# Layer 0 scores of a two-layer cross-attention kernel: stacked high and low halves in 128 rows, or in two tiles of 64 rows

## The chip, the cores and the metric

The kernel runs on the 8 cores of one Trainium2 chip, each core by itself: no core waits for another. Time is the device time of the slowest core, in microseconds (us).

## The reference

Two sequences of 512 tokens with 256 channels pass through two layers. Each layer adds a gated cross-attention over 1024 context positions and then a gated feed-forward part. The part that the change touches is the attention of layer 0: 16 heads of 16 channels.

```python
# layer 0: N_HEADS = 16, KEY_SIZE = 16, query: the normalised x, key and value: the context
q = proj(query, wq, bq)
k = proj(key, wk, bk)
v = proj(value, wv, bv)
scores = jnp.einsum('bhqd,bhkd->bhqk', q, k) / np.sqrt(KEY_SIZE)
scores = jnp.where(mask[:, None, :, :], scores, -1000000000.0)
attn = jax.nn.softmax(scores, axis=-1)
x = jnp.einsum('bhqk,bhkd->bhqd', attn, v)
```

Behind it come a feed-forward part with ternary weights, in layer 1 an attention of 16 heads of 64 channels with an added bias, and a feed-forward part with 4-bit quantised weights.

## The kernel before, in words

Each core has 128 queries (one tile of one sequence) and all 1024 keys of its sequence. The program for each engine is written out by hand, with semaphores between them; nothing is reordered by a scheduler.

To keep the accuracy of float32 with fast matmuls (fp32r), keys and queries are split into a high part, rounded to fp32r, and a low part, the rest. A product is then high times high, high times low and low times high (in layer 0 low times low comes along).

Layer 0 works on 8 pairs of heads, `PAIRS`. A pair's keys are 32 channels (two heads of 16). The projected keys lie in `k0_hi` and `k0_lo`, 128 channels in 128 partitions, in two chunks `c`, each of two halves of 512 keys. ScalarE makes the high part of each half out of PSUM (`high_keys0`, semaphore `k0hi`), VectorE the low part (`low_keys0`, `k0lo`). SyncE then moves them with DMAs into `k0`, where each pair has 128 partitions: high, low, high, low, 32 rows each, all 1024 keys (L357 to L368). That is four DMAs of 128 KB a pair and 32 in all; `K0S[p]` counts those of pair `p`. Behind them on SyncE's queue stand the loads of `wo0` and `wk1`, then a wait for all the key DMAs, and then the loads of `wq1`, `wv1` and `fside`.

The queries of a pair stand in `q0` four times over: rows 0 to 63 hold the high part and rows 64 to 127 the low part. `h` is the head of the pair; the column `side_sb[:, h]` has zeros in the 16 channels of the other head, and the scale of a quarter. ScalarE makes the high parts in all rows (`high_queries0`), VectorE the low parts of the first four pairs (`low_queries0`, L1200), GpSimd those of the last four (L427 to L440). So one matmul of 128 rows over 512 keys gives the sum of all four products, and a head's scores are two matmuls, one for each half of the keys (`scores0`, L581 to L593). Each half goes to its own PSUM bank of `ps_s[:, t % 2]`.

For each head `t` the order on TensorE is: scores of head `t + 3`, eight transpositions of the probabilities of head `t` (`turn_probs`, L549, full-size 128x128), and, from head 4 on, two key chunks' worth of the values' matmuls of the group of four heads before (`weigh_values`, L659, tiles with 32 columns). After a group's last chunk, the spread reciprocals are transposed (L664, full-size). The scores of head `t` wait until VectorE has read those of head `t - 2` (`max`). VectorE takes the row maximum of each head (L1121), copies a part of the transposed probabilities out of PSUM (L1141) and makes reciprocals (L1128); ScalarE takes the exponential and copies the rest; GpSimd spreads reciprocals (L451) between splits of layer 1's weights (L409, L411). In layer 0, heads 1 to 3 have projections of values around them (L521).

In layer 1, `scores1` (L595 to L609) works with 64 rows: the two heads of a pair lie in rows 0 to 63 and 64 to 127, and their matmuls alternate between the two.

Of the kernel before, what the change touches and what calls it, by code (L numbers as in the profile page):

```python
# [17 lines left out]
P = 128  # L18
# [92 lines left out]
def build(nc, x, ctxT, mask, fside, rows, cols, wq0, wk0, wv0, wo0, w_tern, wq1, wk1, wv1, wp1, w_ff, ident, out):  # L111
    loads = dict(x=x, ctxT=ctxT, mask=mask, fside=fside, cols=cols, wq0=wq0, wk0=wk0, wv0=wv0, wo0=wo0,
                 w_tern=w_tern, wq1=wq1, wk1=wk1, wv1=wv1, wp1=wp1, ident=ident)
    with ExitStack() as st:
# [84 lines left out]
        with ExitStack() as here:  # L199
            pt0 = sb("pt0", [P, 2, L0.side, KC, P], stack=here)  # L200
            k0 = sb("k0", [P, PAIRS, SK], F32R, here)
            v0 = sb("v0", [P, KC, HEADS, L0.width], stack=here)
            q0 = sb("q0", [P, 2, PAIRS, P], F32R, here)
# [138 lines left out]
        def _(sp):  # L342
# [16 lines left out]
            for c in range(DC):  # L359
                sp.wait_ge(G["k0hi"], 2 * c + 2)  # L360
                for i in range(P // w):
                    p = c * (P // w) + i
                    for part, src in enumerate((k0_hi, k0_lo)):
                        if part == 1:
                            sp.wait_ge(G["k0lo"], 2 * c + 2)
                        for at in (part * w, (part + 2) * w):
                            sp.dma_start(k0[at:at + w, p, :].bitcast(F32),  # L367
                                         src[i * w:(i + 1) * w, c, :].bitcast(F32)).then_inc(K0S[p], 16)  # L368
# [21 lines left out]
        def _(pool):  # L390
# [36 lines left out]
            low, scaled = slice(P // 2, P), q0_raw[P // 2:P, 0:512]  # L427
# [3 lines left out]
            for h in range(2):  # L431
# [3 lines left out]
                q = q0[low, h, 4:8, :].rearrange("p n q -> p (n q)")  # L435
                pool.tensor_scalar(scaled, q0_raw[low, 512:1024], side_sb[low, h:h + 1], 0.0, ALU.mult, ALU.add
                                   ).then_inc(G["q0scaled"], 1)
                pool.wait_ge(G["q0scaled"], h + 1)
                pool.tensor_tensor(q, scaled, q.bitcast(F32), ALU.subtract).then_inc(G["q0lo"], 1)
# [57 lines left out]
        def _(pe):  # L497
# [84 lines left out]
            def scores0(t):  # L582
# [7 lines left out]
                for half in range(2):  # L590
                    cols = slice(half * 512, (half + 1) * 512)
                    mm = pe.matmul(ps_s[:, t % 2, cols], q0[:, h, p, :], k0[:, p, cols], start=True, stop=True)  # L592
# [280 lines left out]
        def _(act):  # L873
# [39 lines left out]
            def high_queries0(half):  # L913
                act.wait_ge(G["q0raw"], half + 1)
                for h in range(2):
                    act.activation(q0[:, h, 4 * half:4 * half + 4, :].rearrange("p n q -> p (n q)"),
# [158 lines left out]
        def _(dve):  # L1075
# [124 lines left out]
            def low_queries0(h):  # L1200
                low = slice(P // 2, P)
                dve.wait_ge(G["q0hi"], h + 1)
                q = q0[low, h, 0:4, :].rearrange("p n q -> p (n q)")
                dve.scalar_tensor_tensor(out=q, in0=q0_raw[low, 0:512], scalar=side_sb[low, h:h + 1],
                                         in1=q.bitcast(F32), op0=ALU.mult, op1=ALU.subtract
                                         ).then_inc(G["q0lo"], 1)
# [353 lines left out]
```

## Time and profile before

| what | us |
|---|---|
| median of 3 runs | 193.44 (192.84 to 194.69) |
| profiled execution, its own time | 193.55 |
| its span on the slowest core, core 0 | 191.8 |
| spans of all cores | 188.5 to 191.8 |
| TensorE matmuls busy (1649) | 176.4, 92% of the span |
| TensorE weight loads busy (1650) | 143.9, 75% |
| VectorE busy | 142.4, 74% |
| ScalarE busy | 120.8, 63% |
| GpSimd busy | 59.7, 31% |
| DMA, all queues | 15.68 MB |
| key DMAs into `k0` (L367) | 32 of 128 KB, 2.4 from issue to landing |

The span runs from the first to the last instruction of the slowest core; the rest of the time lies around it. A busy TensorE isn't at its peak, as its matmuls are pipelined and their ends are modelled: the distance between the starts of two matmuls says more than the duration of one. In rows of the timeline, "x2" joins instructions of one kind that follow each other, and the second number is from the start of the first to the end of the last. Each of the values' fp32 matmuls (L659) has two records in the trace. In brackets stands how long the engine was idle before, and what ended that.

### The profile page before, as it was taken

What the parts mean: (1) busy time and instruction counts of PE and PEld (TensorE: products, weight loads), DVE (VectorE), ACT (ScalarE), POOL (GpSimd) and SP (SyncE); (2) the same over time, 40 slices, a digit from 0 to 9 for tenths busy, and PEclk for the clock granted to TensorE, in tenths of its full rate; (3) what the DMA queues carried; (4) which work ended last, traced back from release to release, by engine and by line L of the source; (5) the groups of instructions that cost most, each with busy time, mean ns of one, the idle gap of its engine ahead of it and who ended that gap; (6) DMA issues with size and microseconds to landing.
All of it is one profiled execution on the core that took longest, in us unless ns stands there. A gap on an engine that the chain in (4) does not pass through costs nothing.

```text
span 191.8 us, 4217 instructions; the slowest of 8 cores (188.5 to 191.8 us)
## 1 busy us (share of the span) xinstructions
PE 176.4 (92%) x1649; PEld 143.9 (75%) x1650; DVE 142.4 (74%) x314; ACT 120.8 (63%) x212; POOL 59.7 (31%) x70
## 2 busy tenths in 40 slices
PE   7298989999999999999999999999999989987783
PEld 7045977777777789888887888878788878884672
DVE  3136799979899897884869788757678896384993
ACT  5253769998976056379465766757467796086330
POOL 8017580000867920000004622435233464200000
PEclk9858999999999999999999999999999999999999
DMA  6992768859969400000000000000005000000000
GB/s 131 197 235 55 176 154 192 197 134 365 415 224 311 200 3 0 0 0 0 5 3 2 0 0 3 0 0 5 0 0 217 5 2 3 0 3 0 3 0 27
DMA packets 5251, 15.68 MB, mean 82 GB/s; under 512 B 1008, under 2 KB 2032, under 8 KB 4336
## 3 DMA queue, kind: packets, MB, share of 16 engines
q1 hardware_dynamic: 4800, 15.21, 27.5%
q8 instruction: 13, 0.21, 0.5%
q10 hardware_dynamic: 432, 0.20, 0.5%
q14 instruction: 6, 0.05, 0.1%
HBM read 11.09 MB, written 0.13 MB: 59 GB/s over the span
## 4 chain that ended last, share of the span: by engine, by line
PE 56%; DVE 16%; SPq 11%; DMA 8%; issue 4%; POOL 2%; ACT 2%; DVEq 0%; POOLq 0%; ACTq 0%
SPq L367 10%; PE ps_t L549 8%; PE ps_j L532 7%; PE ps_t L543 7%; PE ps_o L659 7%; PE ps_s L608 7%; DMA t_ctxT<-ctxT_dram 4%; DMA t_wk<-wk_dram 4%; PE ps_s L532 3%; PE ps_s L705 3%; PE ps_j L543 2%; PE ps_t L800 2%; PE ps_s L825 2%; PE ps_o L532 2%; PE ps_o L543 2%
## 5 line engine op out<-in xcount | busy, mean ns | idle before, releaser
L885 ACT ACTIVATE t_probs<-t_probs,t_negmax 128x1024 f32<-128x1024 f32 x32 | 37.0, 1155 | 8.3 <-DVE t_negmax L1121 8.2
L897 ACT ACTIVATE t_pt<-ps_t 128x512 f32<-128x512 f32 x43 | 24.0, 597 | 12.1 <-PE ps_t L549 12.0
L549 PE MATMUL ps_t<-t_ident,t_probs 128*128 128x128 f32 x216 | 29.9, 276 | 0.8 <-DVE t_pt L1141 0.8
L549 PEld LDWEIGHTS ps_t<-t_ident,t_probs 128*128 128x128 f32 x216 | 24.3, 140 | 6.7 <-issue 3.1
L659 PE MATMUL ps_o<-t_pt,t_v 128*64 128x128 f32 (+1 forms) x416 | 23.1, 279 | 0.9 <-DVE t_attn L1155 0.9
L1121 DVE CUSTOM_DVE_ANT_0 t_probs<-ps_s,t_mask_bias 128x1024 f32<-128x1024 f32 x16 | 19.4, 1219 | 2.3 <-PE ps_s L592 2.2
L659 PEld LDWEIGHTS ps_o<-t_pt,t_v 128*64 128x64 f32 (+1 forms) x416 | 16.5, 124 | 5.3 <-issue 4.2
L478 POOL TENSOR_TENSOR t_w_fp<-t_w_fp,t_wblk 128x512 bf16<-128x512 bf16 x12 | 12.7, 1058 | 24.7 <-DVE t_w_fp L1374 24.7
L1121 DVE CUSTOM_DVE_ANT_0 t_probs<-ps_s,t_fside 128x1024 f32<-128x1024 f32 x16 | 19.4, 1214 | 0.4 <-PE ps_s L608 0.4
L451 POOL TENSOR_SCALAR t_rec_wide<-t_rec 128x128 f32<-128x128 f32 x12 | 4.0, 336 | 44.1 <-DVE t_rec L1132 27.8
L721 PE MATMUL ps_t<-t_clock 128*128 128x128 bf16 x214 | 14.5, 235 | 2.8 <-POOL t_clock L391 1.0
L721 PEld LDWEIGHTS ps_t<-t_clock 128*128 128x128 bf16 x214 | 13.7, 106 | 3.3 <-issue 1.1
L1377 DVE SCALAR_TENSOR_TENSOR t_w_raw<-t_w_square,t_w_raw 128x512 f32<-128x512 bf16 x12 | 11.0, 914 | 4.6 <-ACT t_w_square L1028 4.5
L1222 DVE TENSOR_TENSOR t_k_lo<-ps_j,t_k_hi 128x512 fp32r<-128x512 f32 x10 | 6.8, 684 | 10.0 <-ACT t_k_hi L976 10.0
L474 POOL TENSOR_TENSOR t_w_raw<-t_w_raw,t_wblk 128x512 f32<-128x512 f32 x12 | 13.2, 1105 | 1.7 <-DVE t_wblk L1352 1.7
L592 PE MATMUL ps_s<-t_k,t_q 128*128 128x512 f32 x32 | 11.0, 430 | 0.7 <-DVE t_k_lo L1216 0.7
L543 PE MATMUL ps_t<-t_wv_hi,t_ctx_hi 128*128 128x256 f32 x36 | 11.0, 306 | 0.0
L543 PE MATMUL ps_t<-t_wv_lo,t_ctx_hi 128*128 128x256 f32 x36 | 10.2, 282 | 0.0
L705 PE MATMUL ps_s<-t_ctxT,t_wk 128*128 128x512 f32 x8 | 6.7, 959 | 3.8 <-DMA t_ctxT<-ctxT_dram 3.8
L543 PE MATMUL ps_t<-t_wv_hi,t_ctx_lo 128*128 128x256 f32 x36 | 10.2, 282 | 0.0
L976 ACT ACTIVATE t_k_hi<-ps_j 128x512 fp32r<-128x512 f32 x10 | 6.0, 598 | 6.6 <-PE ps_j L532 6.6
L1381 DVE SCALAR_TENSOR_TENSOR t_w_fp<-t_w_square,t_w_raw 128x512 bf16<-128x512 bf16 x12 | 9.0, 753 | 0.4
(247 smaller groups left out, 432.8 us busy)
## 6 DMA issues: line engine op xcount, KB each, us to landing
t_w_raw<-w_ff_dram SPq DMA_DIRECT2D x3, 1024.0 KB, 9.2
t_k<-t_k_hi SPq DMA_DIRECT2D x16, 128.0 KB, 2.4
t_k<-t_k_lo SPq DMA_DIRECT2D x16, 128.0 KB, 2.4
t_wk<-wk_dram SPq DMA_DIRECT2D x1, 1024.0 KB, 7.6
t_wq<-wq_dram SPq DMA_DIRECT2D x1, 1024.0 KB, 6.3
t_wv<-wv_dram SPq DMA_DIRECT2D x1, 1024.0 KB, 9.7
t_wp<-wp_dram SPq DMA_DIRECT2D x1, 1024.0 KB, 6.0
t_ctxT<-ctxT_dram SPq DMA_DIRECT2D x2, 256.0 KB, 6.2
```

The lines of the kernel that those rows point to most:

```text
L367: sp.dma_start(k0[at:at + w, p, :].bitcast(F32), src[i * w:(i + 1) * w, c, :].bitcast(F32)).then_inc(K0S[p], 16)
L474: pool.tensor_tensor(w, w, spread(sub_blocks(3, i), SUB), ALU.mult).then_inc(G["wover"], 1)
L478: pool.tensor_tensor(blocks(sub(w_fp4, i)), blocks(sub(w_fp4, i)), spread(sub_blocks(2, i), SUB), ALU.mult).then_inc(G["wfp4"], 1)
L532: mm = pe.matmul(bank[:, cols], w, k, start=(n == 0), stop=(n == len(terms) - 1))
L543: mm = pe.matmul(bank[:, i * D:(i + 1) * D], k, w, start=(n == 0), stop=(n == len(terms) - 1))
L549: mm = pe.transpose(bank[:, i * P:(i + 1) * P], piece, eye)
L608: mm = pe.matmul(ps_s[:, h, cols], q[rows, p, :], k[rows, slot, cols], start=(i == 0), stop=(i == len(terms) - 1))
L659: mm = pe.matmul(weighed[j * w:(j + 1) * w, :], values, pt[:, g % 2, j, c, :], start=(c == 0), stop=(c == KC - 1), skip_group_check=True)
L721: pe.matmul(bank, clock[:, :], clock[:, :], start=True, stop=True)
L885: act.activation(probs[:, t % NB, :], probs[:, t % NB, :], ACT.Exp, scale=-1.0, bias=negmax[:, n, t:t + 1], accum_out=den[:, n, t:t + 1]). ...
L897: act.activation(pt[:, g % 2, t % L.side, chunks, :].rearrange("p c q -> p (c q)"), turn_bank(L, t, half)[0], ACT.Copy).then_inc(s["copyac ...
L1121: dve.tensor_tensor_reduce(out=probs[:, t % NB, :], in0=ps_s[:, t % 2, :], in1=mask_bias[:, :] if L is L0 else fside_sb[:, :], scale=-1.0, ...
```

## The change

`k0` has half the columns: a pair's 128 partitions now hold high and low for the first 512 keys in rows 0 to 63, and high and low for the last 512 keys in rows 64 to 127. There are still four DMAs a pair, each of 32 rows and 512 keys, 64 KB. Each waits for the half that it moves. The queries have two tiles, `q0_hi` and `q0_lo`, each with the same values in all four row groups, so that the low part is made in 128 partitions in place of 64. A head's scores are four matmuls of 64 rows: high queries on each half, then low queries on each half, added in the same bank. Sizes and places of all later tiles in memory stay the same (`behind_q0_lo` is never used).

```diff
--- before.py
+++ after.py
@@ -198,9 +198,11 @@
 
         with ExitStack() as here:
             pt0 = sb("pt0", [P, 2, L0.side, KC, P], stack=here)
-            k0 = sb("k0", [P, PAIRS, SK], F32R, here)
+            k0 = sb("k0", [P, PAIRS, SK // 2], F32R, here)
+            q0_lo = sb("q0_lo", [P, 2, PAIRS, P], F32R, here)
+            sb("behind_q0_lo", [P, 2 * PAIRS * P], stack=here)
             v0 = sb("v0", [P, KC, HEADS, L0.width], stack=here)
-            q0 = sb("q0", [P, 2, PAIRS, P], F32R, here)
+            q0_hi = sb("q0_hi", [P, 2, PAIRS, P], F32R, here)
             tern_in = sb("w_tern", [P, DC, D], I32, here)
             with ExitStack() as inner:
                 wv0_sb = sb("wv0", [P, DC, D], stack=inner)
@@ -357,15 +359,15 @@
 
             w = 2 * DIM0
             for c in range(DC):
-                sp.wait_ge(G["k0hi"], 2 * c + 2)
                 for i in range(P // w):
                     p = c * (P // w) + i
-                    for part, src in enumerate((k0_hi, k0_lo)):
-                        if part == 1:
-                            sp.wait_ge(G["k0lo"], 2 * c + 2)
-                        for at in (part * w, (part + 2) * w):
+                    for half in range(2):
+                        for part, (src, made) in enumerate(((k0_hi, "k0hi"), (k0_lo, "k0lo"))):
+                            sp.wait_ge(G[made], 2 * c + half + 1)
+                            at = 2 * w * half + w * part
                             sp.dma_start(k0[at:at + w, p, :].bitcast(F32),
-                                         src[i * w:(i + 1) * w, c, :].bitcast(F32)).then_inc(K0S[p], 16)
+                                         src[i * w:(i + 1) * w, c, half * 512:(half + 1) * 512].bitcast(F32)
+                                         ).then_inc(K0S[p], 16)
             load("wo0")
 
             load("wk1")
@@ -424,7 +426,7 @@
                                ).then_inc(G["maskbias"], 1)
 
 
-            low, scaled = slice(P // 2, P), q0_raw[P // 2:P, 0:512]
+            scaled = q0_raw[:, 0:512]
             pool.wait_ge(LD["cols"], 16)
             pool.wait_ge(G["q0lo"], 2)
             pool.wait_ge(G["maskbias"], 1)
@@ -432,11 +434,11 @@
                 pool.wait_ge(G["q0hi"], 3 + h)
                 if h:
                     pool.wait_ge(G["q0lo"], 3)
-                q = q0[low, h, 4:8, :].rearrange("p n q -> p (n q)")
-                pool.tensor_scalar(scaled, q0_raw[low, 512:1024], side_sb[low, h:h + 1], 0.0, ALU.mult, ALU.add
+                hi, lo = (q[:, h, 4:8, :].rearrange("p n q -> p (n q)") for q in (q0_hi, q0_lo))
+                pool.tensor_scalar(scaled, q0_raw[:, 512:1024], side_sb[:, h:h + 1], 0.0, ALU.mult, ALU.add
                                    ).then_inc(G["q0scaled"], 1)
                 pool.wait_ge(G["q0scaled"], h + 1)
-                pool.tensor_tensor(q, scaled, q.bitcast(F32), ALU.subtract).then_inc(G["q0lo"], 1)
+                pool.tensor_tensor(lo, scaled, hi.bitcast(F32), ALU.subtract).then_inc(G["q0lo"], 1)
 
             pool.wait_ge(G["q0lo"], 4)
 
@@ -587,9 +589,11 @@
                     pe.wait_ge(G["k0lo"], 2 * t + 2)
                 pe.wait_ge(K0S[p], 64)
                 pe.wait_ge(G["q0lo"], 1 + h + 2 * (p // 4))
-                for half in range(2):
-                    cols = slice(half * 512, (half + 1) * 512)
-                    mm = pe.matmul(ps_s[:, t % 2, cols], q0[:, h, p, :], k0[:, p, cols], start=True, stop=True)
+                for part, q in enumerate((q0_hi, q0_lo)):
+                    for half in range(2):
+                        rows = slice(half * P // 2, (half + 1) * P // 2)
+                        mm = pe.matmul(ps_s[:, t % 2, half * 512:(half + 1) * 512], q[rows, h, p, :], k0[rows, p, :],
+                                       start=(part == 0), stop=(part == 1))
                 mm.then_inc(s["scores"], 1)
 
             def scores1(p):
@@ -913,7 +917,7 @@
             def high_queries0(half):
                 act.wait_ge(G["q0raw"], half + 1)
                 for h in range(2):
-                    act.activation(q0[:, h, 4 * half:4 * half + 4, :].rearrange("p n q -> p (n q)"),
+                    act.activation(q0_hi[:, h, 4 * half:4 * half + 4, :].rearrange("p n q -> p (n q)"),
                                    q0_raw[:, half * 512:(half + 1) * 512], ACT.Copy, scale=side_sb[:, h:h + 1]
                                    ).then_inc(G["q0hi"], 1)
 
@@ -1198,11 +1202,10 @@
                                   ).then_inc(G["q0raw"], 1)
 
             def low_queries0(h):
-                low = slice(P // 2, P)
                 dve.wait_ge(G["q0hi"], h + 1)
-                q = q0[low, h, 0:4, :].rearrange("p n q -> p (n q)")
-                dve.scalar_tensor_tensor(out=q, in0=q0_raw[low, 0:512], scalar=side_sb[low, h:h + 1],
-                                         in1=q.bitcast(F32), op0=ALU.mult, op1=ALU.subtract
+                hi, lo = (q[:, h, 0:4, :].rearrange("p n q -> p (n q)") for q in (q0_hi, q0_lo))
+                dve.scalar_tensor_tensor(out=lo, in0=q0_raw[:, 0:512], scalar=side_sb[:, h:h + 1],
+                                         in1=hi.bitcast(F32), op0=ALU.mult, op1=ALU.subtract
                                          ).then_inc(G["q0lo"], 1)
 
             def take_values0(tp):
```

On TensorE, in the middle of layer 0, this is the order before, from the values' matmuls (L659) of one head to those of the second head behind it:

```order
L659 MATMUL ps_o<-t_pt,t_v 32x128 x8
L592 MATMUL ps_s<-t_k,t_q 128x512 x2
L549 MATMUL ps_t<-t_ident,t_probs 128x128 x8
L659 MATMUL ps_o<-t_pt,t_v 32x128 x8
L664 MATMUL ps_o<-t_ident,t_rec_wide 128x128
L592 MATMUL ps_s<-t_k,t_q 128x512 x2
L549 MATMUL ps_j<-t_ident,t_probs 128x128 x4
L549 MATMUL ps_t<-t_ident,t_probs 128x128 x4
L659 MATMUL ps_o<-t_pt,t_v 32x128 x8
```

The same place after (line numbers have moved: L663 is L659, L551 is L549, L668 is L664, L595 is L592):

```order
L663 MATMUL ps_o<-t_pt,t_v 32x128 x8
L595 MATMUL ps_s<-t_k,t_q_hi 128x512 x2
L595 MATMUL ps_s<-t_k,t_q_lo 128x512 x2
L551 MATMUL ps_t<-t_ident,t_probs 128x128 x8
L663 MATMUL ps_o<-t_pt,t_v 32x128 x8
L668 MATMUL ps_o<-t_ident,t_rec_wide 128x128
L595 MATMUL ps_s<-t_k,t_q_hi 128x512 x2
L595 MATMUL ps_s<-t_k,t_q_lo 128x512 x2
L551 MATMUL ps_j<-t_ident,t_probs 128x128 x4
L551 MATMUL ps_t<-t_ident,t_probs 128x128 x4
```

One row of two matmuls has become two rows of two, and nothing else has moved. The printed 128x512 is the output; that each now reads 64 rows stands in the diff.

SyncE's queue at the first key DMAs, before:

```order
L367 DMA t_k<-t_k_hi 32x1024 [waits s_k0hi]
L367 DMA t_k<-t_k_hi 32x1024
L367 DMA t_k<-t_k_lo 32x1024 [waits s_k0lo]
L367 DMA t_k<-t_k_lo 32x1024
L367 DMA t_k<-t_k_hi 32x1024 x2
L367 DMA t_k<-t_k_lo 32x1024 [waits s_k0lo]
```

And after:

```order
L368 DMA t_k<-t_k_hi 32x512 [waits s_k0hi]
L368 DMA t_k<-t_k_lo 32x512 [waits s_k0lo]
L368 DMA t_k<-t_k_hi 32x512 [waits s_k0hi]
L368 DMA t_k<-t_k_lo 32x512 [waits s_k0lo]
L368 DMA t_k<-t_k_hi 32x512 [waits s_k0hi]
L368 DMA t_k<-t_k_lo 32x512 [waits s_k0lo]
```

Each DMA moves half as many keys, high and low alternate, and each has a wait of its own. The first two now go by the first half alone.

## Rows read from the trace of the kernel before

**Rows 1.** Cores: span and mean granted clock of the slowest core

```profile
core 0: 191.8 us, clock 0.982
```

**Rows 2.** The page, part 4: the chain's shares by line

```profile
SPq L367 10%; PE ps_t L549 8%; PE ps_j L532 7%; PE ps_t L543 7%; PE ps_o L659 7%; PE ps_s L608 7%; DMA t_ctxT<-ctxT_dram 4%; DMA t_wk<-wk_dram 4%; PE ps_s L532 3%; PE ps_s L705 3%; PE ps_j L543 2%; PE ps_t L800 2%; PE ps_s L825 2%; PE ps_o L532 2%; PE ps_o L543 2%
```

**Rows 3.** Chain in order of time, core 0: start us, us, what

```profile
18.80 0.51 SPq L367
...
38.91 0.59 SPq L367
...
52.56 0.34 PE ps_o L664
```

**Rows 4.** Waits of TensorE's matmuls, 37 to 55 us: total, times, longest

```profile
PE ps_o L664 <- POOL t_rec_wide L451: 0.2, 1, 0.2
```

**Rows 5.** Busy time by stretch: PE, PEld, DVE, ACT, POOL, then PEclk, DMA share, GB/s

```profile
22.44:37.48 15.04, 13.85 (x110) 11.64 (x108) 14.55 (x29) 13.15 (x24) 4.26 (x5) 1.00 0.81 184
37.48:52.66 15.18, 15.01 (x188) 11.43 (x185) 12.88 (x30) 14.25 (x28) 4.04 (x5) 1.00 0.86 297
...
65.00:150.00 85.00, 84.95 (x676) 70.79 (x676) 65.10 (x139) 53.90 (x99) 23.75 (x28) 1.00 0.04 14
```

**Rows 6.** Timeline of TensorE in layer 1: start us, us, engine, line, operation

```profile
83.58 0.28 PE L543 MATMUL ps_j<-t_wv_lo,t_ctx_hi 128*128 128x256 f32 x1
83.70 0.28 PE L543 MATMUL ps_j<-t_wv_hi,t_ctx_lo 128*128 128x256 f32 x1
83.91 0.50 PE L608 MATMUL ps_s<-t_k_hi,t_q_hi 64*128 64x512 f32 x2
84.25 0.40 PE L608 MATMUL ps_s<-t_k_lo,t_q_hi 64*128 64x512 f32 x2
84.48 0.39 PE L608 MATMUL ps_s<-t_k_hi,t_q_lo 64*128 64x512 f32 x2
...
85.18 0.39 PE L608 MATMUL ps_s<-t_k_hi,t_q_lo 64*128 64x512 f32 x2
85.50 1.09 PE L549 MATMUL ps_t<-t_ident,t_probs 128*128 128x128 f32 x8
```

**Rows 7.** Timeline of TensorE, layer 0, scores of heads 1 to 3

```profile
25.18 0.72 PE L592 MATMUL ps_s<-t_k,t_q 128*128 128x512 f32 x2 [0.69 <-DVE t_k_lo L1216]
...
27.17 1.09 PE L592 MATMUL ps_s<-t_k,t_q 128*128 128x512 f32 x4
```

**Rows 8.** Timeline of TensorE, layer 0, heads 10 and 11

```profile
41.12 0.65 PE L659 MATMUL ps_o<-t_pt,t_v 128*32 128x128 f32 x16
41.70 0.73 PE L592 MATMUL ps_s<-t_k,t_q 128*128 128x512 f32 x2
42.27 1.03 PE L549 MATMUL ps_t<-t_ident,t_probs 128*128 128x128 f32 x8
...
43.81 0.33 PE L664 MATMUL ps_o<-t_ident,t_rec_wide 128*128 128x128 f32 x1
43.89 0.71 PE L592 MATMUL ps_s<-t_k,t_q 128*128 128x512 f32 x2
44.44 0.60 PE L549 MATMUL ps_j<-t_ident,t_probs 128*128 128x128 f32 x4
```

**Rows 9.** Waits, 27 to 39 us: total, times, longest

```profile
PEld ps_t L549 <- DVE t_pt L1141: 1.0, 2, 0.6
...
DVE t_probs L1121 <- PE ps_s L592: 0.4, 1, 0.4
```

**Rows 10.** Timeline of SyncE's queue: DMA issues

```profile
16.44 1.24 SPq L367 DMA_DIRECT2D t_k<-t_k_hi  x2
...
40.53 0.45 SPq L344 DMA_DIRECT2D t_wk<-wk_dram  x1
```

**Rows 11.** Timeline of GpSimd

```profile
23.86 0.69 POOL L436 TENSOR_SCALAR t_q_raw<-t_q_raw,t_cols 64x512 f32<-64x512 f32 x1 [2.22 <-DVE t_q L1204]
...
54.44 0.62 POOL L409 TENSOR_SCALAR t_wv_hi<-t_wv 128x512 fp32r<-128x512 f32 x1 [1.93 <-DMA t_wv<-wv_dram]
```

## The prediction

> **What bounds the kernel now.** I read the cores first: the slowest, core 0, has a span of 191.8 us [rows 1], and the profiled execution took 193.55 us, so 1.75 us lie around the span. The median of the runs shown is 193.44 us; the sum below is made against the span and then put on the median.
>
> Next the chain of work that ended last. Its largest single line is SyncE's issuing of the key transfers (10% of the span at L367), and TensorE lines follow [rows 2]. In order of time it shows why that line is so large: thirty issues of 0.59 us run one behind the other, from 18.80 us to the last at 38.91, 0.69 us apart on the mean; behind them come the loads of `wo0` and `wk1`, GpSimd's split of `wk1`, its spread of the reciprocals, and then the transposition L664 on TensorE at 52.56 [rows 3]. A reader could take from this that the transfers set the end. But a chain that was followed back names what came last, not by how much. The waits of TensorE between 37 and 55 us hold one entry for this path, 0.2 us [rows 4]: TensorE had reached L664 only 0.2 us before the reciprocals did.
>
> So I looked at the busy times by stretch. From the first scores (22.44) to head 8 (37.48) VectorE is busy 14.55 of 15.04 us; from head 8 to head 15 (52.66) TensorE is busy 15.01 of 15.18 us; in layer 1, from 65 to 150, it is busy 84.95 of 85.00, at full granted clock all through [rows 5]. The reader is to see three stages: first VectorE with TensorE close behind, then TensorE alone, then TensorE alone to the end. What layer 0 gains or loses goes through layer 1 unchanged.
>
> **The change part by part: the matmuls.** A head had two matmuls of 128 rows and gets four of 64 rows, two that use rows 0 to 63 and two that use rows 64 to 127. Layer 1's scores already have that form, and show its price. The two of a pair start together (they are one row, x2), and pairs follow at 0.23 us: 84.25 to 84.48 [rows 6]. Two full matmuls also stand at 0.23 apart: the four of heads 2 and 3 take 1.09 us from start to last end [rows 7], which is three steps of 0.23 and one duration of 0.40. So streaming costs the same: two steps a head before and after.
>
> What is new is the change of shape. Into 64 rows: L543 runs at 0.12 us a matmul (83.58 to 83.70), but the first pair stands 0.21 behind it, and the second pair 0.34 behind the first in place of 0.23: 0.09 + 0.11 = 0.20. Out of it: the last pair at 85.18, the transpositions at 85.50, so 0.32 in place of 0.23, and eight transpositions take 1.09 in place of 1.03 [rows 6, 8]: 0.09 + 0.06 = 0.15.
>
> The Trainium skill has a rule that speaks against this change: TensorEngine Tiling (Array Packing), Key Properties, says that going from one tiling mode to another, other than from tile to tile, drains TensorE. By that rule a head between two 32-column groups has one drain more than before, and a head between full-size matmuls two more. By this rule, the trace agrees, with 0.15 and 0.35 us.
>
> In the steady stretch a head is: the values' matmuls in 32 columns (L659), scores, eight transpositions, values again. From 32 columns into full shape the trace already has such a step: the pair of L592 takes 0.73 us behind L659 at 41.70, against 0.63 where two matmuls stand 0.23 apart (the 1.09 above less two steps of 0.23) [rows 7, 8]. That step only turns into one from 32 columns to 64 rows, and I take it at the same price. The step out is new: +0.15 for heads 8, 9, 10, 12, 13, 14. Head 11 stands behind the full-size L664; before, L664 to scores was 0.08 and scores to transpositions 0.55 (43.81, 43.89, 44.44); after, 0.20 + 0.34 + 0.32, and 0.06 in the transpositions: +0.29. Together 6 x 0.15 + 0.29 = 1.2 us. Head 15's 0.29 isn't on the path, as VectorE's last maximum stands behind L664 and the first group's results, not behind the scores.
>
> In the first stretch, heads 0 to 7 stand between full-size matmuls and cost 0.35 each, heads 2 and 3 together only once. Head 0 is free: head 1 waits 0.69 us for VectorE's low keys at 25.18 [rows 7]. Head 1 costs 0.20 on its way out; heads 2 with 3, 4, 5, 6, 7 cost 5 x 0.35: 1.95 us on TensorE. Against this stand the waits for VectorE's copies, 1.0 us in two waits between 27 and 39 us [rows 9]. VectorE itself waits only once, 0.42 us for the scores of head 2 at 27.83 [rows 9], and that release moves by 0.20 + 0.20 = 0.4 us, so VectorE carries 0.4 of it anyway. 1.95 - 1.0 gives +0.9 at head 8. Bounds: 0 if VectorE hides it all (not below 0.4 by the row just named), 1.95 if the waits do not shrink. I take 0.9.
>
> **The transfers.** 32 issues remain, each now of 64 KB. An issue takes 0.59 us, and a load of 1024 KB is issued in less (0.45 us) [rows 3, 10], so the bytes don't set it, and I leave it as it is. Bounds: 0.45 to 0.69 us each; the former would end the queue 5 us sooner, and the path would gain no more than below. The order gains one place: before, the first two issues go out at 16.44 and the third waits until 18.80 for the low part of the second half [rows 3, 10]; after, three have gone before that wait, as the first half's high and low part are there earlier. So the queue ends 0.6 us sooner, and the halved bytes can only bring landings forward. Worth on the path: the 0.2 us wait at L664, no more. TensorE then comes to L664 1.8 us later and meets the reciprocals ready. The wait for `wv1` on GpSimd (1.93 us at 54.44 [rows 11]) shrinks too, and no other engine waits for it. If that cover were gone, the price would be the 0.2 us again; nothing points to it, as these transfers move earlier and their users later. Nothing is queued anew behind SyncE's added waits but key issues and the loads of `wo0` and `wk1`, and each added wait is for a tile made long before its turn comes, but for the first pair's.
>
> **The queries.** VectorE's and GpSimd's low parts now fill 128 partitions in place of 64. GpSimd's 64x512 took 0.69 us at 23.86, its 128x512 of the same operation 0.62 at 54.44 [rows 11]. The count of partitions costs nothing. Bound: 0 to 0.1 us.
>
> **Sum.** 0.9 + 1.2 - 0.2 = +1.9 us, less 0.1 for cores whose waits for `wv1` were longer: +1.8. Span 193.6, time 195.3 by the profiled execution, 195.2 on the median: 0.9% slower. Bounds: 0.4 + 1.2 - 0.2 = +1.4 at the low end of the known terms; +2.9 if the first stretch hides nothing.
>
> **The rivals.**
> First, the transfers do set the pace and the change pays. For it: 10% of the chain and a queue that ends 0.6 us sooner, with half the bytes. Against it: the wait is 0.2 us. This decides if the steps in and out of 64 rows hide in the pipeline (in layer 1 they don't) so that TensorE still reaches L664 before the reciprocals: then the gain is 0.2 to 0.6 us, 192.8 to 193.2 us.
> Second, the pairs don't overlap with these operands. Each head then has two more steps of 0.23 us: 7 heads x 0.46 = 3.2 behind head 8, and some 2.5 ahead of it: +7.5 in all, 201 us. Against it: the pairs of layer 1 write two banks, as these do.
> Third, VectorE hides most of the first stretch: then +1.0 to +1.4, 194.5 to 194.9 us. For it: it is busy 97% of that stretch.
> Fourth, nothing hides, and head 15 counts too: 1.95 + 1.2 + 0.3 = +3.4, 196.9 us. Against it: the two waits that are there to be filled.
>
> **How the numbers follow.** My forecast, with 194.9 to 195.9 us around it, 0.57; the third 0.25; the first 0.07; the fourth 0.07; the second 0.04. A measurement of this kernel tells about 1% (1.9 us) from no change, so 195.4 us is the line: half of my forecast, the fourth and the second lie above it, 0.40; the first lies under 191.5 only if it brings three times what I gave it, and I leave 0.05 for that; the rest is 0.55. The range of 193.6 to 196.3 leaves out the first rival at one end, the second and fourth at the other.
>
> **What would show it.** Right: in the steady stretch a head takes 2.26 us in place of 2.11, the step from the last pair to the transpositions is 0.32, pairs start together, the last key issue ends some 0.6 us sooner, the wait at L664 is gone, and layer 1 has its old length. Wrong: a head of 2.11 us, or one of over 2.4; head 8 late by less than 0.4 or more than 1.9 us after head 1; a layer 1 of another length.

## The result, and the profile after

The changed kernel takes 195.16 us (median of 16 runs) beside 193.53 us of the kernel before on the same chip: ratio 1.0078, 95% interval 1.0056 to 1.0100, so 1.5 us slower by the ratio and 1.6 by the medians. One far longer run of each kernel (211.0 us, and 214.9 us with 0.81 to 0.90 of the clock on one die) is left out of the ratio. The forecast was 195.2.

The page's fourth part, the chain that ended last, of the kernel after (it answers [rows 2]):

```profile
PE 71%; DVE 16%; DMA 4%; ACT 3%; issue 3%; SPq 1%; DVEq 0%; ACTq 0%
```

SyncE's 10% are gone from the chain. Its first issues and the last one on the slowest core, core 2, the span of which is 193.3 us (timeline; [rows 3] and [rows 10] before):

```profile
13.59 0.61 SPq L368 DMA_DIRECT2D t_k<-t_k_hi  x1
14.44 0.56 SPq L368 DMA_DIRECT2D t_k<-t_k_lo  x1
15.33 0.51 SPq L368 DMA_DIRECT2D t_k<-t_k_hi  x1
...
36.86 0.59 SPq L368 DMA_DIRECT2D t_k<-t_k_lo  x1
```

The last issue stands 15.0 us behind the first scores (21.86 us); on the slowest core before it was 16.5 us. In the median of the eight cores it is 14.3 us in place of 15.5. An issue still takes 0.59 us, with half the bytes. What the chain lost there, TensorE took up. Busy time by stretch, from the first scores to head 8, to head 15, and in layer 1 (columns as in [rows 5]):

```profile
21.86:37.34 15.48, 15.48 (x125) 11.55 (x124) 14.38 (x29) 13.58 (x26) 4.27 (x5) 1.00 0.40 99
37.34:53.68 16.34, 16.34 (x202) 10.98 (x198) 12.81 (x30) 13.86 (x26) 4.38 (x6) 1.00 0.76 267
65.00:150.00 85.00, 84.65 (x669) 70.53 (x669) 65.10 (x138) 53.56 (x98) 24.46 (x29) 1.00 0.06 22
```

TensorE is now busy all through both stretches of layer 0, at full granted clock. The second is 16.34 us long, where 15.18 stood. Its timeline around heads 11 and 12 ([rows 8] before):

```profile
43.55 0.65 PE L663 MATMUL ps_o<-t_pt,t_v 128*32 128x128 f32 x16
44.12 0.33 PE L668 MATMUL ps_o<-t_ident,t_rec_wide 128*128 128x128 f32 x1
44.38 0.50 PE L595 MATMUL ps_s<-t_k,t_q_hi 64*128 64x512 f32 x2
44.72 0.40 PE L595 MATMUL ps_s<-t_k,t_q_lo 64*128 64x512 f32 x2
45.05 0.66 PE L551 MATMUL ps_j<-t_ident,t_probs 128*128 128x128 f32 x4
45.54 0.60 PE L551 MATMUL ps_t<-t_ident,t_probs 128*128 128x128 f32 x4
46.07 0.65 PE L663 MATMUL ps_o<-t_pt,t_v 128*32 128x128 f32 x16
46.64 0.50 PE L595 MATMUL ps_s<-t_k,t_q_hi 64*128 64x512 f32 x2
46.98 0.40 PE L595 MATMUL ps_s<-t_k,t_q_lo 64*128 64x512 f32 x2
```

Pairs start together (x2), 0.34 apart; heads follow at 2.26 us (44.38 to 46.64), and the way from the full-size L668 into 64 rows is 0.26 us, where 0.08 stood.

A core's time is best split at the first score matmul of a head, as the timelines of all cores give it. Medians of the eight cores, us:

| stretch | before | after | difference |
|---|---|---|---|
| head 0 to 1 | 2.74 (1.91 on two cores) | 2.29 | -0.45 |
| head 1 to 8 | 12.32 | 13.19 | +0.87 |
| head 8 to 14 | 12.73 | 13.82 | +1.09 |
| head 14 to 15 | 2.28 (2.19 to 2.46) | 2.52 | +0.24 |
| head 15 to the last projection by `wo0` | 12.20 (12.06 to 12.68) | 11.97 (11.90 to 12.59) | -0.23 |
| from there to the last matmul that reads `wp` | 101.95 | 101.95 | 0 |

The sum is +1.5 us. Two rows need care, as their differences hang in part on where the split falls.

The first row. Counted from VectorE's first operation that makes raw queries (it writes `q0_raw`), the heads stand like this on core 2, before

```profile
17.31 0.69 DVE L1195 TENSOR_TENSOR t_q_raw<-ps_t,t_cols 128x512 f32<-128x512 f32 x1 [0.60 <-PE ps_t L549]
20.38 0.63 PE L592 MATMUL ps_s<-t_k,t_q 128*128 128x512 f32 x2
23.12 0.73 PE L592 MATMUL ps_s<-t_k,t_q 128*128 128x512 f32 x2 [0.70 <-DVE t_k_lo L1216]
```

and after:

```profile
18.70 0.69 DVE L1199 TENSOR_TENSOR t_q_raw<-ps_t,t_cols 128x512 f32<-128x512 f32 x1 [0.60 <-PE ps_t L551]
21.86 0.51 PE L595 MATMUL ps_s<-t_k,t_q_hi 64*128 64x512 f32 x2
24.15 0.50 PE L595 MATMUL ps_s<-t_k,t_q_hi 64*128 64x512 f32 x2
```

Head 0 follows 3.06 us behind it before and 3.15 after (medians of the cores; 3.07 and 3.16 here), head 1 5.81 and 5.45. So 0.36 of the 0.45 us is gained, and 0.09 is head 0's own later start, which the table leaves out. With it the sum is +1.6 us, as the medians have it.

The last row but one. Counted from L664 (L668) ahead of head 15, core 3 has before

```profile
51.73 0.33 PE L664 MATMUL ps_o<-t_ident,t_rec_wide 128*128 128x128 f32 x1
52.95 1.22 DVE L1121 CUSTOM_DVE_ANT_0 t_probs<-ps_s,t_mask_bias 128x1024 f32<-128x1024 f32 x1
```

and after:

```profile
52.72 0.33 PE L668 MATMUL ps_o<-t_ident,t_rec_wide 128*128 128x128 f32 x1
53.94 1.22 DVE L1125 CUSTOM_DVE_ANT_0 t_probs<-ps_s,t_mask_bias 128x1024 f32<-128x1024 f32 x1
```

VectorE's last maximum follows 1.22 us behind it in both, and the last projection 12.16 us, the shortest on any core of either kernel. Head 15's scores themselves start 0.26 us behind it in place of 0.09. So 0.17 of the 0.23 us only moves from one row of the table to the next. The other 0.06 is less than what the cores of one execution differ by: this way takes 12.16 to 12.78 us before, 12.16 to 12.85 after.

Three things ask for a cause: is it the shape alone that costs; what gave 0.36 us ahead of head 1; and what makes the last stretch differ between cores.

### The profile page after: what moved, and what is told of

Same layout as the page of the kernel before. It is cut to its first block, busy times and chain, and to the rows that moved or that the text cites. A ratio compares the mean times of both kernels' runs of the same rounds, so it can differ in the third digit from the quotient of the medians.

```text
span 193.3 us, 4282 instructions; the slowest of 8 cores (190.2 to 193.3 us)
## 1 busy us (share of the span) xinstructions
PE 179.6 (93%) x1682; PEld 143.0 (74%) x1682; DVE 142.5 (74%) x314; ACT 121.0 (63%) x212; POOL 59.5 (31%) x70
## 4 chain that ended last, share of the span: by engine, by line
PE 71%; DVE 16%; DMA 4%; ACT 3%; issue 3%; SPq 1%; DVEq 0%; ACTq 0%
PE ps_t L551 12%; PE ps_o L663 9%; PE ps_j L534 7%; PE ps_t L545 7%; PE ps_s L612 7%; PE ps_s L595 5%; DMA t_ctxT<-ctxT_dram 4%; PE ps_s L534 3%; PE ps_j L545 2%; PE ps_j L551 2%; PE ps_s L709 2%; PE ps_t L804 2%; PE ps_s L829 2%; PE ps_o L534 2%; PE ps_j L523 2%
## 5 line engine op out<-in xcount | busy, mean ns | idle before, releaser
L551 PE MATMUL ps_t<-t_ident,t_probs 128*128 128x128 f32 x216 | 30.1, 278 | 0.4 <-DVE t_pt L1145 0.4
L551 PEld LDWEIGHTS ps_t<-t_ident,t_probs 128*128 128x128 f32 x216 | 23.8, 141 | 7.7 <-issue 5.7
L663 PE MATMUL ps_o<-t_pt,t_v 128*64 128x128 f32 (+1 forms) x416 | 23.1, 279 | 1.1 <-DVE t_attn L1159 0.9
L663 PEld LDWEIGHTS ps_o<-t_pt,t_v 128*64 128x64 f32 (+1 forms) x416 | 16.5, 124 | 5.6 <-issue 4.4
L884 ACT ACTIVATE t_ln<-t_mv,t_eps 128x1 f32<-128x1 f32 x4 | 1.2, 295 | 12.3 <-DVE t_mv L1103 12.3
```

Of the source, the lines that this page charges most:

```text
L551: mm = pe.transpose(bank[:, i * P:(i + 1) * P], piece, eye)
L663: mm = pe.matmul(weighed[j * w:(j + 1) * w, :], values, pt[:, g % 2, j, c, :], start=(c == 0), stop=(c == KC - 1), skip_group_check=True)
```

## The experiments

**The shape and the transfers apart.** `e1` has the old keys and transfers and takes the matmuls of 64 rows; rows 0 to 63 serve the first half and rows 64 to 127 the second, so half of the products are left out.

```diff
-                for half in range(2):
-                    cols = slice(half * 512, (half + 1) * 512)
-                    mm = pe.matmul(ps_s[:, t % 2, cols], q0[:, h, p, :], k0[:, p, cols], start=True, stop=True)
+                for part in range(2):
+                    for half in range(2):
+                        cols = slice(half * 512, (half + 1) * 512)
+                        rows = slice(half * P // 2, (half + 1) * P // 2)
+                        mm = pe.matmul(ps_s[:, t % 2, cols], q0[rows, h, p, :], k0[rows, p, cols],
+                                       start=(part == 0), stop=(part == 1))
```

> The kernel before with its old keys, queries and transfers; only the scores' matmuls are cut to 64 rows, four a head, each pair on rows 0 to 63 and 64 to 127. Each half of the keys gets one row group's products twice, so half of the products is left out. Theory (stepping into and out of 64 rows costs 0.15 us behind the 32-column matmuls, 0.33 behind full-size ones): heads 0.15 or 0.33 us further apart from head 8 on, head 1 to head 8 longer by 0.9, the slot of head 15 at 16.3 us behind head 8 in place of 14.9; the wait at head 1 stays at about 2.7 us from head 0, as the queries' code is the old one; 195.2 to 195.8 us. Rival (the new transfers or the queries make the changed kernel slower): this one stays at 193.5.

`e2` is the changed kernel with two full-size matmuls a head, of the high queries alone (the low queries' products are left out).

```diff
-                for part, q in enumerate((q0_hi, q0_lo)):
-                    for half in range(2):
-                        rows = slice(half * P // 2, (half + 1) * P // 2)
...
+                for half in range(2):
+                    mm = pe.matmul(ps_s[:, t % 2, half * 512:(half + 1) * 512], q0_hi[:, h, p, :], k0[:, p, :],
+                                   start=True, stop=True)
```

> The changed kernel with its new keys, queries and transfers, but the scores again two full-size matmuls of 128 rows a head, with the high queries alone; the low queries' products are left out. Theory: no step in shape, so heads stand 2.11 us apart again and head 8 to head 15 takes 14.9; what is left of the change is a gain: no wait at L664 (0.25), head 1 released 0.35 to 0.45 us sooner after head 0: 192.8 to 193.3 us. Rival (transfers or queries cost): 195.2.

`e1`: 195.81 us, ratio 1.0065 (1.0042 to 1.0088); 13.18, 13.82 and 2.52 us in the three middle stretches, as in the changed kernel. `e2`: 193.75 us, ratio 0.9965 (0.9943 to 0.9988); 12.33, 12.73 and 2.19 (medians), as before without the wait. On two of its cores head 15 is still 0.10 and 0.36 us late, and on one, where GpSimd's split of `wk1` starts some 5 us or more sooner than on the others, the stretch from head 8 to 14 takes 13.57. `e1`, with the old transfers, has no such wait: it goes because TensorE comes later, and not by the new transfers. So the shape alone makes all of the loss between heads 1 and 15, whichever keys it reads, and the rest of the change gains a little. In `e1` head 1 follows head 0 after 2.65 us, and VectorE's first raw queries after 5.80: the 0.36 does not come with the shape, and head 0's steps delay head 1 by nothing. In `e2` it is 5.44 us, with the gain.

**Do the pairs overlap by their order?** `e3` issues both parts of a half, then both of the other.

```diff
-                for part, q in enumerate((q0_hi, q0_lo)):
-                    for half in range(2):
+                for half in range(2):
+                    for part, q in enumerate((q0_hi, q0_lo)):
```

> The changed kernel with the four matmuls of a head in another order: both of the first half (rows 0 to 63), then both of the second (rows 64 to 127); nothing is left out. Theory (two matmuls go side by side only in different row groups): the second of one group and the first of the other still overlap, so a head takes three steps of 0.23 in place of two: +0.23 us a head, 2.49 in place of 2.26 from head 8 on, some 3 us in all: 198 us. Rival (row groups don't overlap, the pairs' starts in the trace only look so): 195.2, as the changed kernel.

That expectation fell: 195.57 us, ratio 1.0058 (1.0031 to 1.0085), heads still 2.26 us apart. Timeline of core 2:

```profile
38.85 0.50 PE L595 MATMUL ps_s<-t_k,t_q_hi 64*128 64x512 f32 x2
39.19 0.40 PE L595 MATMUL ps_s<-t_k,t_q_lo 64*128 64x512 f32 x2
```

The program has high, low, high, low; the records start as high and high together, 0.34 us later low and low. The third matmul, of the other rows, starts ahead of the second, in all 16 heads of all cores. The two high ones start 7 ns apart (median), and 3 ns in the changed kernel, where they stand side by side in the program. That speaks for the engine and against a program that was put in another order before it ran.

`e7` takes the overlap away: all four matmuls of a head use rows 0 to 63 (the second half's keys are left out).

```diff
-                        rows = slice(half * P // 2, (half + 1) * P // 2)
+                        rows = slice(0, P // 2)
```

> The changed kernel with all four matmuls of a head on rows 0 to 63 (the second half's keys are left out of the products, those of the first stand in for them). It measures what the overlap of the pairs is worth. If the pairs overlap in the changed kernel and cannot here, each head has two more steps of 0.23 us: 2.26 + 0.46 = 2.7 us a head between heads 8 and 14, 13.2 us plus some 2.5 to 3.2 from head 1 to head 8, and 201 to 202 us in all, ratio to before 1.035 to 1.045. If the overlap is not what carries the changed kernel: 2.26 us a head and 195.2 us.

202.21 us, ratio 1.0393 (1.0334 to 1.0452); 16.60 us between heads 8 and 14, which is 2.77 a head. Timeline of core 0:

```profile
44.23 0.73 PE L595 MATMUL ps_s<-t_k,t_q_hi 64*128 64x512 f32 x2
44.80 0.62 PE L595 MATMUL ps_s<-t_k,t_q_lo 64*128 64x512 f32 x2
45.35 0.66 PE L551 MATMUL ps_t<-t_ident,t_probs 128*128 128x128 f32 x4
```

The two pairs start 0.57 us apart in place of 0.34. Each head is 0.46 longer, two steps of 0.23. This is the price of the second rival, and the overlap is what the changed kernel has in its place.

**What made head 1 earlier.** The only other work ahead of it that changed is VectorE's on the low queries. It fills 128 partitions in place of 64, and no longer writes where it reads. `e5` is the kernel before with a tile of its own for that result (low queries of the first four pairs left out); `e6` is the changed kernel with the operation on partitions 64 to 127 only, `e12` with partitions 0 to 63 only (in both the low queries' products are left out).

```diff
# e5, in low_queries0
-                dve.scalar_tensor_tensor(out=q, in0=q0_raw[low, 0:512], scalar=side_sb[low, h:h + 1],
+                apart = q0_apart[low, h, :, :].rearrange("p n q -> p (n q)")
+                dve.scalar_tensor_tensor(out=apart, in0=q0_raw[low, 0:512], scalar=side_sb[low, h:h + 1],
# e6, in low_queries0; e12 has low = slice(0, P // 2)
-                dve.scalar_tensor_tensor(out=lo, in0=q0_raw[:, 0:512], scalar=side_sb[:, h:h + 1],
+                low = slice(P // 2, P)
+                dve.scalar_tensor_tensor(out=lo[low, :], in0=q0_raw[low, 0:512], scalar=side_sb[low, h:h + 1],
```

> The kernel before, but VectorE's two operations on the low queries of the first four pairs write to a tile of their own, still on 64 partitions (the low queries of these pairs are left out of the products; their rows hold high queries). The question is why head 1 follows head 0 after 2.29 us in the changed kernel and after 2.74 us in the one before. Theory A, writing in place costs it: VectorE's next instruction starts 0.66 us behind the second of the two (0.78 before), head 1 follows head 0 after 2.3 to 2.4 us, and the run is 0.2 to 0.4 us faster than before, 0.998 to 0.999. Theory B, the count of partitions costs it: 0.78 us and 2.74 us as before, same time. Theory C, neither: VectorE is late because of what runs beside it, and the interval stays near 2.74 us though the operation takes 0.66.

> The changed kernel, but VectorE's operation on the low queries fills 64 of the 128 partitions; the four matmuls of a head take high queries for both parts (the low queries' products are left out). Theory A (in place costs it): nothing changes, 0.66 us to the next instruction, 2.29 us from head 0 to head 1. Theory B (64 partitions cost it): 0.78 us and 2.5 to 2.7 us. The time is the changed kernel's within 0.3 us by A, up to 0.4 us longer by B.

> The changed kernel, but VectorE's operation on the low queries fills partitions 0 to 63 (where e6 filled 64 to 127; the four matmuls take high queries for both parts, so the low queries' products are left out). Writing in place has fallen as a cause, 64 partitions from row 64 on is shown to bring the delay. Theory B1, the count of partitions: 0.78 us from the second low-query operation to the next one and 2.65 us from head 0 to head 1, as in e6. Theory B2, the start: an operation that starts in another row group than the one ahead of it waits for its end (the Trainium skill, VectorE: DVE Perf Modes, Two Vector instructions with no wait between them, has such a rule): 0.66 us and 2.29 us as in the changed kernel, though 64 partitions are filled. Time: before times 1.008 by B2.

`e5`: ratio 1.0006 (0.9971 to 1.0042), 2.63 to 2.76 us on seven cores. `e6`: 1.0078 (1.0048 to 1.0109), 2.64 to 2.67 us on seven cores. So writing in place is not the cause. `e12`: 2.29 to 2.31 us on all eight cores (ratio 1.0109, 1.0074 to 1.0143). VectorE's timeline in `e6`, core 1:

```profile
21.06 0.69 DVE L1199 TENSOR_TENSOR t_q_raw<-ps_t,t_cols 128x512 f32<-128x512 f32 x1
21.78 0.75 DVE L1208 SCALAR_TENSOR_TENSOR t_q_lo<-t_q_raw,t_cols,t_q_hi 64x512 fp32r<-64x512 f32 x1
22.57 1.41 DVE L1220 SCALAR_TENSOR_TENSOR t_k_lo<-ps_s,t_cols,t_k_hi 128x512 fp32r<-128x512 f32 x2
```

And in `e12`, core 7:

```profile
21.80 0.67 DVE L1199 TENSOR_TENSOR t_q_raw<-ps_t,t_cols 128x512 f32<-128x512 f32 x1
22.40 0.73 DVE L1208 SCALAR_TENSOR_TENSOR t_q_lo<-t_q_raw,t_cols,t_q_hi 64x512 fp32r<-64x512 f32 x1
23.06 1.39 DVE L1220 SCALAR_TENSOR_TENSOR t_k_lo<-ps_s,t_cols,t_k_hi 128x512 fp32r<-128x512 f32 x2
```

Both fill 64 partitions. In `e6` the operation starts 0.72 behind an operation of 0.69, and the next one 0.79 behind it: each waits for the end of the one ahead. In `e12` it is 0.60 behind one of 0.67, and 0.66: each starts before the one ahead has ended. The difference is the partition at which the operation starts, 64 beside neighbours that start at 0. Counted on core 2 of both runs, it costs VectorE 0.12 us behind the first of the two operations and 0.12 and 0.13 on the two sides of the second; ahead of the first VectorE waits for ScalarE in any case. That is 0.37 us, and head 1 comes 0.36 to 0.37 sooner in `e12` than in `e6`. The Trainium skill, VectorE: DVE Perf Modes, section Two Vector instructions with no wait between them, has this rule: an instruction whose operands start in another group of partitions than those of the one ahead waits until the earlier ones have finished. By this rule, the trace agrees. With this delay head 1 follows after 2.65 us in the changed kernel; without it TensorE comes to head 1 with no idle time, at 2.29, just as VectorE's keys are ready. No run's time resolves a gain of this size: `e12` has it and `e6` has not, and the ratio of `e12` is the higher one, with intervals that overlap. It is read from the traces.

**The last stretch, and a version that gains.** `e4` is the kernel before with three groups of 32 rows (keys high, low, high; queries high, high, low), so 24 transfers of 128 KB and two matmuls of 96 rows a head. Low times low is left out.

```diff
-                        for at in (part * w, (part + 2) * w):
+                        for at in ((0, 2 * w) if part == 0 else (w,)):
...
-                    mm = pe.matmul(ps_s[:, t % 2, cols], q0[:, h, p, :], k0[:, p, cols], start=True, stop=True)
+                    mm = pe.matmul(ps_s[:, t % 2, cols], q0[0:3 * P // 4, h, p, :], k0[0:3 * P // 4, p, cols],
+                                   start=True, stop=True)
```

> The kernel before with 96 rows: high keys, low keys, high keys against high, high, low queries, three DMAs a pair in place of four (24 in all), full reach of 1024 keys, low queries made in 32 partitions; low times low is left out, as in layer 1. Theory: 96 rows are no other tiling than 128, so heads stay 2.11 us apart; the key queue ends 8 issues, 5 us, sooner, which is worth the wait at L664 of 0.25 us and nothing more: 193.0 to 193.4 us. Rival 1: 96 rows step like 64: 195. Rival 2 (transfers set the pace): 191 or less.

`e8` makes its low queries from the high ones of rows 0 to 31 and writes them to rows 64 to 95.

```diff
-                low = slice(P // 2, 3 * P // 4)
+                low, high = slice(P // 2, 3 * P // 4), slice(0, P // 4)
...
+                dve.scalar_tensor_tensor(out=lo, in0=q0_raw[high, 0:512], scalar=side_sb[high, h:h + 1],
```

> The 96-row kernel (two full-shape matmuls, three key parts in 24 transfers, the low-low product left out), with the low queries made from the high ones of rows 0 to 31 and written to rows 64 to 95, so no operation writes where it reads. Theory A: head 1 follows head 0 after 2.3 to 2.4 us in place of 2.74, and the run is 0.2 to 0.4 us faster than the 96-row kernel was: 193.6 to 193.9 us where before takes 194.65, ratio 0.995. Theory B: 2.74 us, ratio 0.997 as the 96-row kernel.

`e4`: 194.05 us, ratio 0.9970 (0.9947 to 0.9994). 96 rows bring no step in shape: head 1 to 8 takes 12.32 us, as before. `e8`: 193.80 us, 0.9966 (0.9930 to 1.0002), with 2.72 to 2.75 us ahead of head 1 on seven cores: its output starts at partition 64 too. Both have no wait at L664, and yet some cores need 12.9 to 13.8 us between heads 8 and 14, where 12.73 is the rule. Timeline of `e8`, core 0:

```profile
43.79 1.27 POOL L411 TENSOR_TENSOR t_wk_lo<-t_wk,t_wk_hi 128x512 fp32r<-128x512 f32 x1
43.84 1.30 DVE L1160 TENSOR_SCALAR t_attn<-t_attn,t_cols 128x128 f32<-128x128 f32 x1
...
45.06 1.21 DVE L1123 CUSTOM_DVE_ANT_0 t_probs<-ps_s,t_mask_bias 128x1024 f32<-128x1024 f32 x1
...
45.36 0.64 PE L660 MATMUL ps_o<-t_pt,t_v 128*32 128x128 f32 x16 [0.95 <-ACT t_pt L898]
```

VectorE's addition of `bv`, SBUF to SBUF, takes 1.30 us in place of 0.29, until GpSimd's subtraction ends (43.79 + 1.27 = 45.06). The next maximum starts late, and TensorE loses 0.95. The transfers ended early (in `e8` the last issue stands 10.3 us behind head 0 in the median of cores), so `wk1` came early, and GpSimd's work on it fell beside this addition. The same meeting stands ahead of the last projection on every core of both kernels, with 1.18 to 1.24 us for the addition, and so makes no difference between them; core 2 of the changed one:

```profile
62.57 1.27 POOL L413 TENSOR_TENSOR t_wk_lo<-t_wk,t_wk_hi 128x512 fp32r<-128x512 f32 x1
62.70 1.23 DVE L1162 TENSOR_SCALAR t_attn<-t_attn,t_cols 128x128 f32<-128x128 f32 x1
...
65.95 0.48 PE L744 MATMUL ps_j<-t_wo,t_attn 128*128 128x256 f32 x1 [0.26 <-DVE t_attn L1162]
```

The Trainium skill, SBUF — State Buffer, section SBUF: two separate sides, says that VectorE and GpSimd share one pair of ports. An instruction of GpSimd, or one of VectorE in a mode that uses two ports, holds it to its end while the other waits; one of VectorE with two inputs in SBUF does so against one of GpSimd that reads SBUF. The addition has one tensor as input, and no run shows its mode by itself. To test if it is the ports, the weighed values times the reciprocals go back to PSUM, and the addition reads them there: in `e9` on the changed kernel, in `e10` on the 96-row kernel, in `e11` on the kernel before.

```diff
-                ins = dve.tensor_tensor(attn[:, g, :], weighed, attn[:, g, :], ALU.mult)
+                product = weighed if L is L0 else attn[:, g, :]
+                ins = dve.tensor_tensor(product, weighed, attn[:, g, :], ALU.mult)
...
-                    ins = dve.tensor_scalar(attn[:, g, :], attn[:, g, :], bv_sb[:, g:g + 1], None, ALU.add)
+                    ins = dve.tensor_scalar(attn[:, g, :], product, bv_sb[:, g:g + 1], None, ALU.add)
```

> The changed kernel, with one edit away from the change: in layer 0 the weighed values times the reciprocals are written back to their PSUM bank, and the addition of bv reads them there, so VectorE's addition no longer reads and writes SBUF alone. Where it stands beside GpSimd's subtraction for a part of wk1 (1.27 us), it takes 1.22 us in place of 0.29 in the profile of every core. Theory A, it waits for GpSimd because both its sides are in SBUF: it now takes 0.3 us on every core, VectorE is 0.9 us sooner with the last group, TensorE's wait of 0.42 us ahead of the last projection goes, and from head 15 to that projection it is 11.5 us on every core in place of 11.9 to 12.6. The time is 0.4 to 0.8 us under the changed kernel's, ratio to before 1.003 to 1.006. Theory B, the 1.22 us has another cause (a semaphore, ScalarE): 1.2 us stays, ratio 1.0078.

> The 96-row kernel with the same edit. On four of its cores and on more of its variant TensorE lost 0.2 to 1.0 us between heads 8 and 14, where the same addition met GpSimd's work on wk1, which starts sooner as fewer transfers stand ahead of wk1's load. Theory A: 12.73 us between heads 8 and 14 on every core, 11.7 us from head 15 to the last projection, time 0.7 to 1.2 us under before's, ratio 0.994 to 0.996, the fastest of all. Theory B (another cause): losses stay, ratio 0.997.

> The kernel before with the same edit, so that the change can be judged with and without the collision. Theory A: the addition takes 0.3 us, head 15 to the last projection 11.6 to 12.2 us in place of 12.06 to 12.7 (VectorE's work on x and the ternary weights still meets GpSimd there), ratio 0.996 to 0.998. The change then costs 1.4 to 2.0 us beside this kernel, as 64-row steps cost TensorE the same. Theory B: ratio 1.000.

The same place in `e9`, core 2:

```profile
63.26 1.28 POOL L413 TENSOR_TENSOR t_wk_lo<-t_wk,t_wk_hi 128x512 fp32r<-128x512 f32 x1
63.40 0.35 DVE L1163 TENSOR_SCALAR t_attn<-ps_o,t_cols 128x128 f32<-128x128 f32 x1
```

Beside the same work of GpSimd the addition now takes 0.35 us, and 1.23 us where both its sides are in SBUF. By the rule of the shared ports, the trace agrees.

| kernel | us | ratio, 95% interval | head 8 to 14 | head 15 to last projection |
|---|---|---|---|---|
| `e9` | 194.67 | 1.0014 (0.9993 to 1.0035) | 13.82 | 11.44 to 11.70 |
| `e10` | 193.12 | 0.9916 (0.9883 to 0.9948) | 12.81 to 12.82 | 11.61 to 11.62 |
| `e11` | 194.50 | 0.9978 (0.9951 to 1.0004) | 12.79 to 12.81 | 11.60 to 12.49 |

`e10` is the fastest, 1.4 us under before's 194.54 on that chip, and its cores agree within 0.04 us in each stretch from head 1 to the last projection. It gained more than I had expected (0.994 to 0.996), though head 8 to 14 takes 0.08 us longer with the product in PSUM, as in `e11`. `e9` beats the changed kernel more than expected as well, 0.6% by the ratios, while its last stretch is 0.5 us shorter (median 11.44 us); the two were timed on two chips, and what the rest is stays open.

Beside `e11` I had expected the change to cost 1.4 to 2.0 us; between the ratios of `e9` and `e11` lie 0.7 us. `e11` shows one reason. On core 0 the waits of TensorE's matmuls hold

```profile
PE ps_o L664 <- POOL t_rec_wide L451: 1.5, 1, 1.5
```

This is the wait of 0.2 us of [rows 4]. `e5` and `e11` don't touch what leads to it, yet head 15 is 0 to 1.6 us late on their 16 cores, over 0.5 us on five of them. It hangs on how early `wk1` lands (GpSimd's split of it starts 23.0 to 26.8 us behind head 0 there, and the late cores are those above 25.6) and is gone wherever TensorE is later or the transfers are fewer.

## Why the prediction came out

- **What bounds the kernel: right.** The 10% of the chain that lay on SyncE were worth the 0.09 us by which head 15 was late in the median of before's cores, and 0.23 to 0.27 us on the three slowest.
- **The steps in and out of 64 rows: right.** The heads follow at 2.26 us as forecast, the step out is 0.32 to 0.33. Head 11's 0.29 is 0.33 (2.52 against 2.19 us), as the way in behind L668 is 0.26 and not 0.20. Head 15's share is off the path, as I had said: VectorE's last maximum stays 1.22 us behind L664. From head 8 to the last projection the least disturbed cores take 26.99 us before and 28.24 after, +1.25 where I had 1.2.
- **The first stretch: right.** +0.9 forecast, +0.87 measured, and TensorE has no wait left in it (busy 15.48 of 15.48 us on the slowest core). The third rival (VectorE hides it) and the fourth (nothing hides) both fall: VectorE has 14.38 us of work in 15.48.
- **"Head 0 is free": right.** In `e1`, with VectorE's work as before, head 1 stands where it stood.
- **"The count of partitions costs nothing": true, and yet the step that failed.** I put the queries at 0 to 0.1 us of cost. They gained 0.36 us, as VectorE's low queries no longer start at partition 64. I had looked at the operation's duration (0.75 and 0.73 us, indeed the same) and not at the distance to its neighbours.
- **The transfers: mechanism right, size not.** The queue ends 1.2 us sooner in the median of cores (1.5 on the slowest), where I had 0.6; why it is more stays open. By `e2` it is worth no more than the wait at L664, as forecast.
- **The wait at L664: mechanism right, size of one execution.** 0.2 us was read from one profile; other executions of the same path show up to 1.6.
- **Layer 1 unchanged: right**, 101.95 us in both.
- **The spread of the last stretch: not foreseen.** Its length moves with where GpSimd's splits fall beside VectorE's work. For the addition of `bv` `e9` to `e11` show it. For VectorE's work on `x` and the ternary weights (1.5 us in place of 0.47 in before's core 5, beside GpSimd's work on `wv1`) it is only argued. The 0.1 us that I took off for waits for `wv1` had no row of its own; 0.06 is what is left there, within the spread.

The forecast of +1.8 us was near the measured 1.5 to 1.6 in part by luck. It lacked a gain of 0.36 us. Against that, the 0.3 us that it took off, for the wait at L664 and for `wv1`, came to 0.15.

Of the rivals, the second is settled by `e7`: without the overlap of the pairs it is 7.6 us more than before, where I had worked out 7.5. The first, that the transfers set the pace and the change pays, would need the steps to hide; they show in full.

## What to carry to other kernels

Halving the bytes of a transfer that isn't waited for gives nothing, while a new shape among matmuls of another shape costs TensorE time at each change: here 0.15 us out of 64 rows, and 0.17 to 0.18 into them from full size. Count the changes of shape, not the columns. Ask of a VectorE operation not only how long it takes but at which partition it starts beside its neighbours, and whether GpSimd reads SBUF at that moment; a step that makes other work earlier can push it into such a meeting. A wait that varies between executions should be read on all cores, not on one. And a stretch that got shorter should be measured once more from an event that the change doesn't move.

## What the runs showed of the hardware that I had not expected

- Matmuls of different row groups start out of the program's order in the records (`e3`: high, high, low, low from a program of high, low, high, low). The Trainium skill, TensorE: Matmul & The Clock Gate, Part 3: Packing small matmuls, states that matmuls start and end in program order; here the trace differs, and the measurement decides.
- A VectorE operation that starts at partition 64 between two that start at 0 costs 0.12 us on each side (`e6` against `e12`).
- VectorE's SBUF to SBUF addition of 128x128 takes 1.2 to 1.3 us beside GpSimd's 1.27 us subtraction, 0.29 alone, and 0.35 beside it when it reads PSUM.
